# Fourteen of fifty node tiles computed beside the heads stage instead of the cosine stage

## The edit

The cosine stage gets the node tiles 0 to 35 in place of 0 to 49, so that its pipeline has 67 events in place of 81. The heads stage gets a pipeline of its own with node tiles 36 to 49: 17 events over 14 rounds, that is one event in most rounds and two in the rounds 4, 9 and 13 (counted from 0). An event of the tiles comes last in each round on TensorE and ScalarE; on VectorE it comes behind the messages of the round before. The pipeline uses four of the eight banks of PSUM, so the products of the heads stage go through two banks in place of four.

```diff
--- before.py
+++ after.py
@@ -2092,7 +2092,8 @@
             vec.tensor_copy(m.carry_x2[:, :], ps_t[1][0:P, 0:D])
 
 
-def heads_phase(nc, m):
+def heads_phase(nc, m, node_tiles):
+
 
     EC, S = m.ecols, m.slots
     NCH, T = EC // G, G // QC
@@ -2111,7 +2112,8 @@
         back = sem("back")
         att, wts = sb("att", [P, G * HEADS]), sb("wts", [P, G * HEADS])
         turned_rows = sb("turned_rows", [P, 2, QC * P])
-        ps_t, ps_q = [bank("ps_t0"), bank("ps_t1")], [bank(f"ps_q{i}") for i in range(4)]
+        ps_t, ps_q = [bank("ps_t0"), bank("ps_t1")], [bank("ps_q0"), bank("ps_q1")]
+        tail = RowsThird(nc, m, ctx, [], node_tiles)
         block = ctx.block()
         order = list(reversed(range(NCH)))
         ROWS_IN = DMA * G
@@ -2132,8 +2134,13 @@
                 if t >= 1:
                     if t + 1 < NCH:
                         load(t + 1)
+                if t < NCH:
+                    for e in share(tail.events, t, NCH):
+                        tail.sync(sp, e)
+                if t >= 1:
                     sp.wait_ge(scan, G * t + 1)
                     sp.dma_start(slots(m.c2)[:, chunk(order[t - 1]), :], sums[:, (t - 1) % 2, :, :]).then_inc(sums_kept[(t - 1) % 2], DMA)
+            tail.sync_end(sp)
             for h in range(2):
                 sp.wait_ge(own_kept[h], DMA * (NCH // 2))
                 sp.wait_ge(sums_kept[h], DMA * (NCH // 2))
@@ -2160,10 +2167,10 @@
             def project(c, q):
                 pe.wait_ge(copied, T * c + q + 1)
                 for n in (2 * q, 2 * q + 1):
-                    need(pe, proj_copied, 2 * T * c + n - 3)
+                    need(pe, proj_copied, 2 * T * c + n - 1)
                     for r in range(2):
                         col = (n % 2) * 2 + r
-                        ins = pe.matmul(ps_q[(2 * T * c + n) % 4][0:P, r * 256:r * 256 + 3 * D],
+                        ins = pe.matmul(ps_q[(2 * T * c + n) % 2][0:P, r * 256:r * 256 + 3 * D],
                                         turned_rows[:, (T * c + q) % 2, col * P:(col + 1) * P], m.wqkv[:, :], start=True, stop=True)
                     ins.then_inc(projected, 1)
 
@@ -2177,6 +2184,8 @@
                 pe.wait_ge(turned, T * (c + 1))
                 pe.nop().then_inc(rows_used, 1)
                 project(c, T - 1)
+                for e in share(tail.events, c, NCH):
+                    tail.tensor(pe, e)
             pe.wait_ge(copied, T * NCH)
             pe.wait_ge(scan, G * NCH + 1)
             pe.matmul(ps_t[0][0:P, 0:ROW2], m.b_mask_t[:, :], sums[:, (NCH - 1) % 2, 0, :], start=True, stop=True).then_inc(carried, 1)
@@ -2189,7 +2198,7 @@
                     if n == 0:
                         need(act, proj_used, c - 1)
                     act.copy(proj[:, c % 2, 2 * n:2 * n + 2, :],
-                             ps_q[(2 * T * c + n) % 4][0:P, :].rearrange("p (a b) -> p a b", a=2)[:, :, 0:3 * D]).then_inc(proj_copied, 1)
+                             ps_q[(2 * T * c + n) % 2][0:P, :].rearrange("p (a b) -> p a b", a=2)[:, :, 0:3 * D]).then_inc(proj_copied, 1)
 
             for c in range(NCH + 1):
                 if c >= 1:
@@ -2203,6 +2212,8 @@
                         if q:
                             copy_projections(c, q - 1)
                     copy_projections(c, T - 1)
+                    for e in share(tail.events, c, NCH):
+                        tail.scalar(act, e)
 
         @block.vector
         def _(vec):
@@ -2245,6 +2256,9 @@
                     own_rows(t)
                 if t >= 1:
                     messages(t - 1)
+                if t < NCH:
+                    for e in share(tail.events, t, NCH):
+                        tail.vector(vec, e)
             vec.wait_ge(carried, 1)
             vec.tensor_copy(m.carry_c2[:, :], ps_t[0][0:P, 0:ROW2])
 
@@ -2461,8 +2475,8 @@
         mean_phase(nc, m, "second_", "second", (m.h1n,), beside=lambda own: (
             None, None, NodeSecond(nc, m, own, w["x"], m.x1t[S:S + N, :], range(early_tiles, tiles))))
         plan_by_src(nc, m)
-        cosine_phase(nc, m, range(N // (LANES * K)))
-        heads_phase(nc, m)
+        cosine_phase(nc, m, range(tiles - EC // G))
+        heads_phase(nc, m, range(tiles - EC // G, tiles))
         third_rows_phase(nc, m, out)
         mean_phase(nc, m, "last_", "last", (out,))
```

## The program it belongs to

```python
Wh = h @ W + b                                    # layer 2: cosine
sim = dot(Wh[row], Wh[col]) / max(|Wh[row]| * |Wh[col]|, EPS)
prop = segment_sum((base * sim)[:, None] * Wh[col], row)      # positive and negative part
x = layernorm(x + scale * (c0 * prop_pos + c1 * prop_neg + c2 * Wh))
q, k, v = x[row] @ Wq, x[col] @ Wk, x[col] @ Wv   # layer 3: heads
att = exp(clip(sum(q * k, per head), -10, 10))
x = layernorm(x + segment_sum(att / (segment_sum(att, row)[row] + 1e-8) * v, row))
```

## Baseline

| | before |
|---|---|
| median of 3 runs | 6330.92 us (6328.17 to 6336.31) |
| the profiled execution | 6356.96 us, span 6354.8 us |
| PE busy | 2387.7 us (38%) |
| DVE busy | 3742.1 us (59%) |
| ACT busy | 2527.6 us (40%) |
| POOL busy | 4169.4 us (66%) |
| DMA | mean 102 GB/s |

### Profiler output for the unedited kernel

One profiled execution on the slowest core, in us unless ns is written; L12 is line 12 of the kernel. 1 busy time (PEld: TensorE's weight loads), 2 busy tenths in 40 slices (PEclk: granted clock), 3 DMA queues, 4 the chain that ended last, 5 costly groups with the idle time before them and its releaser, 6 DMA issues. The chain is left out here.

```text
span 6354.8 us, 55424 instructions
## 1 busy us (share of the span) xinstructions
PE 2387.7 (38%) x13505; PEld 2075.0 (33%) x13505; DVE 3742.1 (59%) x11627; ACT 2527.6 (40%) x5985; POOL 4169.4 (66%) x3941
## 2 busy tenths in 40 slices
PE   2455555236625454134334432343100024443541
PEld 1344444224424343134333332333100023443441
DVE  4555555656646777467777776566565534545552
ACT  1343343147723443156557665232222235551110
POOL 5777777476567551277777730777477776664776
PEclk8777777667756666566666666666555556665555
DMA  3333333223344543234333432444232224435330
GB/s 84 104 109 99 109 112 104 79 79 108 100 110 119 134 122 109 82 83 129 121 109 117 127 114 76 101 98 99 78 106 89 75 92 130 130 125 125 86 75 22
DMA packets 579481, 646.79 MB, mean 102 GB/s; under 512 B 425815, under 2 KB 445915, under 8 KB 579154
## 3 DMA queue, kind: packets, MB, share of 16 engines
q1 hardware_dynamic: 453266, 523.72, 26.3%
q0 software_dynamic: 125888, 119.48, 8.9%
HBM read 314.94 MB, written 338.42 MB: 103 GB/s over the span
## 5 line engine op out<-in xcount | busy, mean ns | idle before, releaser
L1494 POOL DMA_INDIRECT second_rows<-h1n,gnn_a_src x392 | 416.9, 1064 | 240.5 <-issue 119.6
L2312 POOL DMA_INDIRECT x3t<-third_rows_x3f,gnn_b_first_to x392 | 435.1, 1110 | 199.9 <-issue 123.2
L1505 POOL DMA_INDIRECT out<-last_out,gnn_a_to x392 | 418.3, 1067 | 198.4 <-issue 123.3
L1330 POOL DMA_INDIRECT h1n<-spread_rows,gnn_a_to x392 | 401.6, 1025 | 209.0 <-issue 120.2
L1914 POOL DMA_INDIRECT cosine_rows<-x1t,gnn_b_from x392 | 415.8, 1061 | 154.3 <-issue 119.5
L2322 POOL DMA_INDIRECT xsrc<-third_rows_x3e,gnn_b_pos x392 | 391.4, 999 | 189.3 <-issue 123.8
L1918 POOL DMA_INDIRECT cosine_rows<-x1a,gnn_b_dst x392 | 429.9, 1097 | 119.5 <-issue 119.5
L1499 POOL DMA_INDIRECT first_rows<-in_x,by_dst_a_dst x392 | 422.8, 1078 | 119.5 <-issue 119.5
L2149 POOL DMA_INDIRECT heads_rows<-x2t,gnn_b_next x392 | 408.7, 1043 | 133.2 <-issue 124.5
L1494 POOL DMA_INDIRECT first_rows<-in_x,gnn_a_src x392 | 412.5, 1052 | 119.3 <-issue 119.3
L834 PE MATMUL cosine_tl_ps_o<-gnn_wy,cosine_tl_tcp 128*125 128x128 f32 (+1 forms) x1192 | 237.5, 379 | 633.3 <-DVE cosine_tl_y L906 628.5
(11 more groups left out here) (531 smaller groups left out, 9791.2 us busy)
## 6 DMA issues: line engine op xcount, KB each, us to landing
first_nf_xt<-in_x SPq DMA_DIRECT2D x50, 500.0 KB
h1n<-first_nf_h1t SPq DMA_DIRECT2D x50, 500.0 KB
cosine_tl_xt<-x1t SPq DMA_DIRECT2D x50, 500.0 KB
x3t<-cosine_tl_x3t SPq DMA_DIRECT2D x50, 500.0 KB
third_rows_no_xt<-x3t SPq DMA_DIRECT2D x50, 500.0 KB
out<-third_rows_no_outt SPq DMA_DIRECT2D x50, 500.0 KB
spread_ns_xt<-in_x SPq DMA_DIRECT2D x31, 500.0 KB
x1t<-spread_ns_x1t SPq DMA_DIRECT2D x31, 500.0 KB
```

Of the source, the lines that this page charges most:

```text
L1330: pool.indirect_dma_start(out=m.h1n, out_offset=at(m.a_to[:, k:k + 1]), in_=rows[:, c % 3, j, :], in_offset=None, bounds_check=N - 1, oob_ ...
L1494: pool.indirect_dma_start(out=rows[:, h, j, 0:D], out_offset=None, in_=source_tables[0], in_offset=at(m.a_src[:, c * G + j:c * G + j + 1]) ...
L1505: pool.indirect_dma_start(out=source_tables[0], out_offset=at(m.a_to[:, c * G + j:c * G + j + 1]), in_=out[:, c % 2, j, :], in_offset=None ...
L2312: pool.indirect_dma_start(out=m.x3t, out_offset=at(m.b_first_to[:, k:k + 1]), in_=x3f[:, c % 2, j, :], in_offset=None, bounds_check=S + m. ...
```

## Measured

The edit saved 0.81% of the run time.

| | before | after |
|---|---|---|
| median of 4 runs | 6332.44 us | 6279.35 us (6272.39 to 6292.83) |
| ratio, 95% interval | | 0.9919 (0.9901 to 0.9937) |
| span of the profiled execution | 6354.8 us | 6290.9 us |
| first gather of cosine to first gather of heads | 1322.7 us | 1238.0 us |
| first gather of heads to first indirect write of the next stage | 609.8 us | 630.8 us |

The kernel is 53 us faster, where 97 us were forecast. The trace splits the change: the cosine stage gave 84.7 us and not 115, and the heads stage took 21.0 us, where 14 + 4 = 18 were forecast. The error lies in the cosine stage.

A forecast was written before the change was run, and what follows sets the result against it. VectorE and ScalarE, taking turns, were taken to pace the cosine stage, and the gathers the heads stage. The terms -115 + 14 + 4 = -97 us gave 6234 us, range 6208 to 6272.

The forecast's parts named there:

- 115 us off the cosine stage: Cosine stage: 14 rounds each lose a node tile worth 8.2 us, so 115 us off.
- 14 us given back at the end of the heads stage: Last heads round: two tile events, 2 x 7 us of activations, a table load and slower products before the last Exp.
- 4 us for its rounds: Heads stage: an allowance of 4 us added for rounds that run late and slower gathers.
- VectorE and ScalarE pace the cosine stage: Cosine stage: these engines take turns, each busy 58 to 66 of 90 us, and set the pace, not the gathers.
- A tile is worth 8.2 us: Cosine stage, per round: ScalarE 8.6 us and VectorE about 7.5 us a tile; 8.2 us taken as the saving.
- The gathers don't cap the gain: Cosine stage: the last gather starts at 3739 us, nearly 200 us before that stretch ends, so gathers set no limit.
- The heads stage hides the tiles: Heads stage: gathers pace it; VectorE waits 13.5 us a round for products, so a tile's 7.5 us fit there.
- The feared growth of the rounds by 10 us each: Heads stage: tile, Exp and products wait in order, rounds 38 to 48 us, 140 us in all, 6356 us; slower 0.04.
- Two banks fit into the rounds: Heads stage: two banks make a round's products perhaps 3 us later, which fits into the rounds' idle time.

## Afterwards

### Why the prediction was partly right: the direction and the heads stage held, the worth of a tile in the cosine stage did not

The forecast was 97 us faster: 115 us off the cosine stage at 8.2 us a tile, 14 us given back at the end of the heads stage, 4 us for its rounds. Measured were 53 us (6332.44 to 6279.35, ratio 0.9919, 0.9901 to 0.9937), and in the two traces 84.7 us off the cosine stage, 21.0 us on the heads stage and 3.8 us off the rest, with a start 3.6 us later (64 us in all between the two profiled executions; the 53 us are of the medians, and the interval of the ratio reaches from 40 to 63 us). The main cause of the gain is what was forecast: fourteen tiles leave a stage in which they cost 5.6 to 6.1 us each and go to one whose gathers hide them. The main cause of the smaller gain is that a tile taken away gave 6.05 us (84.7 / 14) in place of 8.2: 30 us are missing in the cosine stage. With a quarter of its gathers left out 14 tiles were worth 97.1 us there, so some 12 us of the 30 are the gathers' and some 18 us are the price of a tile, 6.9 us and not 8.2.

- **VectorE and ScalarE pace the cosine stage: right.** Fourteen tiles more in it made it 108.8 us longer, fourteen less 79 to 85 us shorter, and with 50 tiles and a quarter of the gathers left out the time from the first to the last messages stayed at 1161.7 us (1161.6 before).
- **A tile is worth 8.2 us, what it costs on the busier of VectorE and ScalarE: the step that failed, as its size.** It was built from counts times mean durations, but these records overlap. In the timeline of the changed kernel 16 activations take 5.39 us and 16 statistics 2.12 us. By the engines' busy time a tile costs VectorE 5.2 us and ScalarE 6.4 us, and not 7.5 and 8.6; of the 7.5 only the 3.4 us of the statistics came from the rows. With 6.4 us the same rule gives 14 x 6.4 = 90 us, 5 us from what was measured. That is partly luck: the rule leaves out the waits and the gathers, and for 14 tiles more it misses the 108.8 us.
- **VectorE's waits: left out of the forecast.** VectorE waits for ScalarE in 259 us of the 1162 us between the first and the last messages. With 14 tiles more these waits grew by 32 us, so that a tile cost 7.8 us, which is near the forecast for another reason; with 14 less they fell by 6 us only. 33 us of waiting went away inside the tiles and 27 us came back at two other places: 16 us at the first step of a tile event and 11 us at the roots of the messages.
- **The gathers don't cap the gain: wrong for one round.** The last gather was indeed long before the stage's end, but that says nothing of the first rounds. In the second round of the changed kernel the early tile work was done sooner and TensorE then waited 11.6 us for the rows, where it had waited 2.4 us before. With a quarter of the gathers left out, and the 14 tiles copied and not computed, this round took 84.2 us in place of 97.1 and the twelve behind it took what they take in the changed kernel, 988 us. Fourteen tiles were worth 97.1 us of the stage then, in place of 84.7 in the changed kernel, and of 79.1 with all gathers and the same copies. So the gathers took some 12 to 18 us, the larger part of it in that round. The 16 us more of waiting at the first step of a tile event are theirs too: with fewer gathers they are 2 us.
- **What is left.** 97.1 us without the gathers' cap against 108.8 us for 14 tiles more: 12 us. With fewer gathers and 14 tiles less, VectorE waited 12 us more for the roots of the messages, which ScalarE makes behind its early tile work. With 14 tiles more these waits grew as well, by 4 us. That the order of these pieces is what costs the 12 us is read from the waits; no run changed the order, so it stays open.
- **The heads stage hides the tiles: right.** It took 630.8 us in place of 609.8; VectorE's wait for the products fell from 189.2 to 52.8 us and the gathers, from first to last, took 6.2 us longer, where 4 us were forecast for the rounds. The feared growth of the rounds by 10 us each, 140 us in all, did not come.
- **14 us at the end: right in size, not in its make-up.** From the last gather to the next stage's first write the time grew by 14.8 us. From the last round's first transpose to its Exp it went from 19.9 to 28.8 us, 9 us more, held up by 32 activations of the tiles and a table load, as forecast. From Exp to the next stage's first write it went from 55.2 to 61.1 us, which the forecast did not have: the last tile's store was issued behind the last sums, although its data had been there for 14 us. With the tiles done a round earlier and that store issued first, both changed together, the stage took 615.5 us in place of 630.8 and the kernel 6256.03 us (ratio 0.9877, 0.9856 to 0.9898).
- **Two banks fit into the rounds: right, as far as tried.** In the kernel before, two banks in place of four gave a ratio of 1.0002 (0.9988 to 1.0015); beside the tiles they were not tried against four.

### What to carry to other kernels

Take the cost of a group of small instructions from its busy time, or from a timeline row that merges them, and not from count times mean duration. Where engines take turns in program order, price a move by busy time plus the waits that go with it, and don't expect the waits to leave with the work: here adding a piece cost 7.8 us and removing it gave 6, or 6.9 with the gathers out of the way. Ask of every round, the first ones too, whether an engine that isn't the bottleneck will be, and look at what the last round of the receiving stage must finish before it may end.

### What the runs showed of the hardware that was not expected

Neighbouring instructions of one engine overlap in the records. ScalarE's activations of 64 elements are recorded with 430 ns and start every 331 ns (16 of them take 5.39 us, and (5.39 - 0.43) / 15 = 0.331), VectorE's statistics are recorded with 210 ns and start every 127 ns (16 take 2.12 us). For activations the Trainium skill ("ScalarE: Activation LUTs", section "What ACT_TABLE_LOAD costs") has 186 ns + 0.833 ns an element, 93 ns more for each operand that is a pointer, and an overlap of 93 ns between neighbours. An estimate from it, for 64 elements and two pointers, is 425 ns each and 332 ns from start to start; the trace agrees with both within 2%.

The table loads between Exp and Sqrt on ScalarE took 1283 ns each, 27 of them in the heads stage, and in the last round Exp started 1.30 us after the start of its load (4458.74 to 4460.04). The Trainium skill ("ScalarE activation tables: per-element evaluation and per-set limits", section "What a function is on this engine") says that functions of different sets are one load of 1283 ns apart; the trace agrees.
